# Narrow tiles at the start and at the end of an eight-core recurrent block, with warm-up products and a new order of loads

### Which function is being tuned?

```python
def _rglru(x, a_logit, Wx, bx, Wgx, bgx, Wga, bga, Wo, bo, reverse):
    x = x @ Wx + bx
    gate_x = sigmoid(x @ Wgx + bgx)
    a = sigmoid(x @ Wga + bga) * sigmoid(a_logit)
    xin = sqrt(1.0 - a * a) * (gate_x * x)
    h = _linear_scan(a, xin, reverse)          # h[t] = a[t] h[t-1] + xin[t]
    return h @ Wo + bo

def _L0_attn_ref(x, ...):
    xg = gelu(x)
    y = (_rglru(xg, fwd...) + _rglru(xg, bwd..., reverse=True)) / 2 + x
    return gelu(y) @ ld_W + ld_b + x

def _L0_ffn_ref(x, weights, scale, bias):
    w = (weights >= 0.0) * 2.0 - 1.0
    return clip(x @ w.T * scale + bias, -100, 100)

x = L0_attn_x
x = _layernorm(x + _L0_attn_ref(x, ...))
x = _layernorm(x + _L0_ffn_ref(x, ...))
```

### What was edited?

- Phases 1 and 2 forward take the first 1024 columns as four tiles of 256 and the rest as two of 512. The pieces of x lie ready in memory in that order (`xt`), 4 KB for each partition. Two tiles' outputs 0 to 3 come first, then outputs 4 to 7 of both in turn. Piece 1 is issued by ScalarE's queue; the waits that order the loads change with it.
- 26 products of zeros, and one small gelu, stand at the very start.
- The last stage has tiles of 512, 512, 512, 256 and 256 columns; two more rounds of the weave replace the head of the tail; the last rows use other PSUM banks, and the last normalised row a buffer of its own.
- The bias of the second product is added by VectorE (`biased`) and no longer by GpSimd, for all rows.

```diff
-    x_hbm = nc.dram_tensor("x", [D, S], F32, kind="ExternalInput")
+    x_hbm = nc.dram_tensor("x", [128, CH * S], F32, kind="ExternalInput")
+    xt_hbm = nc.dram_tensor("xt", [128, CH * S], F32, kind="ExternalInput")
...
-    def xs_ap(t, kk):
-        return f32v(16384 * (t % 3) + 4096 * kk, 1024)
-    def x_piece(t, kk):
-        return x_hbm.ap()[kk * 256:(kk + 1) * 256, t * 512:(t + 1) * 512].rearrange(
-            "(c p) s -> p c s", c=2)
+    XT = [(0, 256), (256, 256), (512, 256), (768, 256), (1024, 512), (1536, 512)]
+    def xs_ap(i):
+        return f32v(4096 * (i % 12), 1024)
+    def x_piece(i):
+        return xt_hbm.ap()[:, i * 1024:(i + 1) * 1024]
+    def piece_of(t, k):
+        return 2 * t + k // 4 if t < 4 else 8 + 4 * (t - 4) + k // 2
+    def xg_piece(i):
+        if i < 8:
+            c0, n, k0 = 256 * (i // 2), 4, 4 * (i % 2)
+        else:
+            c0, n, k0 = 1024 + 512 * ((i - 8) // 4), 2, 2 * (i % 4)
+        w = 1024 // n
+        return pair(a1[:, k0 * 2048:(k0 + n) * 2048], n)[:, :, c0:c0 + w], pair(xs_ap(i), n)
+    P2F = ([(0, o) for o in range(4)] + [(1, o) for o in range(4)] +
+           [(t, o) for o in range(4, CH) for t in range(2)] +
+           [(t, o) for t in range(2, 6) for o in range(CH)])
...
+    def cols(t):
+        return (512 * t, 512) if t < 3 else (1536 + 256 * (t - 3), 256)
+    def tile_of(j):
+        return (j // 4, j % 4) if j < 12 else (3 + (j - 12) // 2, j % 2)
     def x1v(j):
+        if j == NJ - 1:
+            return bfv(16384, 1024)
...
-        return 0 if j == 14 else 4
+        return 0 if j == 15 else 4
     def b7(i):
-        return 0 if i == 14 else 6
+        return 2 if i == 14 else 4 if i == 15 else 6
...
-        for t in range(NT):
-            for o in range(CH):
-                i = t * CH + o
-                if t == 0:
-                    e.wait_ge(d_wx[o], 16)
-                if i >= 8:
-                    e.wait_ge(s_xbf, i - 7)
-                for k in range(CH):
-                    if o == 0 and k % 2 == 0:
-                        e.wait_ge(s_xg, 4 * t + k // 2 + 1)
-                    mm = e.matmul(bank(i % 8),
-                                  a4[:, o * 1024 + k * 128: o * 1024 + (k + 1) * 128],
-                                  a1[:, k * 2048 + t * 512: k * 2048 + (t + 1) * 512],
-                                  start=k == 0, stop=k == CH - 1)
-                mm.then_inc(s_p2f, 1)
+        e.wait_ge(s_warm, 1)
+        for i in range(26):
+            e.matmul(bank(7), a3[:, 0:128], a3[:, 0:512], start=True, stop=True)
+        for i, (t, o) in enumerate(P2F):
+            c0, w = XT[t]
+            if t == 0:
+                e.wait_ge(d_wx[o], 16)
+            if i >= 8:
+                e.wait_ge(s_xbf, i - 7)
+            for k in range(CH):
+                if o == 0:
+                    e.wait_ge(s_xg, piece_of(t, k) + 1)
+                mm = e.matmul(bank(i % 8)[:, 0:w],
+                              a4[:, o * 1024 + k * 128: o * 1024 + (k + 1) * 128],
+                              a1[:, k * 2048 + c0: k * 2048 + c0 + w],
+                              start=k == 0, stop=k == CH - 1)
+            mm.then_inc(s_p2f, 1)
...
+            c0, w = cols(t)
             for k in ks:
                 c = 8192 * d + o * 1024 + k * 128
-                mm = e.matmul(ps, a4[:, c:c + 128],
-                              hv[:, k * 2048 + t * 512: k * 2048 + (t + 1) * 512],
+                mm = e.matmul(ps[:, 0:w], a4[:, c:c + 128],
+                              hv[:, k * 2048 + c0: k * 2048 + c0 + w],
...
-            t, jj = divmod(j, 4)
+            t, jj = tile_of(j)
+            w = cols(t)[1]
             if j == 0:
                 e.wait_ge(s_y, 6)
                 e.wait_ge(d_wld, 128)
-            else:
-                e.wait_ge(s_r1, min(j, 14))
+            elif j < 15:
+                e.wait_ge(s_r1, j)
             if jj == 0:
                 e.wait_ge(s_g2, 8 * (t + 1))
             for k in range(CH):
                 for c in range(2):
-                    mm = e.matmul(bank(b6(j) + c), g2(t)[:, k * 512 + jj * 128: k * 512 + (jj + 1) * 128],
+                    mm = e.matmul(bank(b6(j) + c), g2(t)[:, k * w + jj * 128: k * w + (jj + 1) * 128],
...
-            elif i == 14:
+            elif i < 14:
+                e.wait_ge(s_sc, i)
+            elif i == 15:
                 e.wait_ge(s_r1, 15)
-            else:
-                e.wait_ge(s_sc, min(i, 14))
...
+        for i in range(2):
+            u5(32 + 4 * i)
+            u5(33 + 4 * i)
+            u6(12 + i)
+            u5(34 + 4 * i)
+            u5(35 + 4 * i)
+            u7(11 + i)
         u6(14)
-        u7(12)
         u6(15)
         u7(13)
         u7(14)
...
+        e.memset(a3[:, 0:512], 0.0).then_inc(s_warm, 1)
...
-        for t in range(NT):
-            for o in range(CH):
-                e.wait_ge(s_p2f, t * CH + o + 1)
-                e.tensor_scalar_add(a2[:, o * 2048 + t * 512: o * 2048 + (t + 1) * 512],
-                                    bank((t * CH + o) % 8), vcol("bxf", o)).then_inc(s_xbf, 1)
+        for i, (t, o) in enumerate(P2F):
+            c0, w = XT[t]
+            e.wait_ge(s_p2f, i + 1)
+            e.tensor_scalar_add(a2[:, o * 2048 + c0: o * 2048 + c0 + w],
+                                bank(i % 8)[:, 0:w], vcol("bxf", o)).then_inc(s_xbf, 1)
...
-        def r2(i):
+        def biased(i):
+            e.wait_ge(s_sc, i + 1)
+            e.tensor_add(f_ap[i % 4], f_ap[i % 4], fbi).then_inc(s_fb, 1)
             e.wait_ge(s_fb, i + 1)
             e.tensor_scalar(f_ap[i % 4], f_ap[i % 4], 100.0, -100.0,
                             ALU.min, ALU.max).then_inc(s_cl, 1)
+        def summed(i):
             e.wait_ge(s_cl, i + 1)
             e.wait_ge(s_x1, i + 1)
             e.scalar_tensor_tensor(f_ap[i % 4], f_ap[i % 4], 1.0, x1v(i),
                                    ALU.mult, ALU.add, accum_out=st("sum2", i)).then_inc(s_r2, 1)
             e.wait_ge(s_r2, i + 1)
             e.tensor_scalar_mul(st("nm2", i), st("sum2", i), -1.0 / D).then_inc(s_n2, 1)
+        def r2(i):
+            biased(i)
+            summed(i)
...
+        for i in range(2):
+            y(32 + 4 * i)
+            r2(10 + i)
+            y(33 + 4 * i)
+            r1(12 + i)
+            y(34 + 4 * i)
+            y(35 + 4 * i)
+            x1(12 + i)
+            scaled(11 + i)
         r1(14)
-        scaled(12)
+        biased(12)
+        r1(15)
         x1(14)
-        r2(12)
-        r1(15)
+        summed(12)
+        x1(15)
         scaled(13)
-        x1(15)
         r2(13)
         scaled(14)
         r2(14)
...
+        e.dma_start(xs_ap(1), x_piece(1)).then_inc(d_x[1], 16)
         e.dma_start(vecs_sb.ap(), vecs_hbm.ap()).then_inc(d_vec, 16)
-        for t in range(NT):
-            for kk in range(4):
-                e.wait_ge(d_x[4 * t + kk], 16)
-                e.activation(pair(a1[:, kk * 4096:(kk + 1) * 4096])[:, :, t * 512:(t + 1) * 512],
-                             pair(xs_ap(t, kk)), AF.Gelu_apprx_tanh).then_inc(s_xg, 1)
+        e.wait_ge(s_warm, 1)
+        e.activation(x1v(2)[:, 0:8], a3[:, 0:8], AF.Gelu_apprx_tanh).then_inc(s_pre, 1)
+        e.wait_ge(s_pre, 1)
+        for i in range(16):
+            e.wait_ge(d_x[i], 16)
+            xg_out, xg_in = xg_piece(i)
+            e.activation(xg_out, xg_in, AF.Gelu_apprx_tanh).then_inc(s_xg, 1)
...
-            if j >= 3:
+            if 3 <= j < 15:
...
-        sq2(10)
-        sq1(12)
-        norm2(10)
-        sq1(13)
-        sq2(11)
+        for i in range(2):
+            gelu(32 + 4 * i)
+            sq2(10 + i)
+            gelu(33 + 4 * i)
+            sq1(12 + i)
+            gelu(34 + 4 * i)
+            gelu(35 + 4 * i)
+            norm2(10 + i)
         sq1(14)
-        norm2(11)
+        sq1(15)
         sq2(12)
-        sq1(15)
         norm2(12)
...
-        for t in range(NT):
-            if t == 1:
-                e.wait_ge(d_wx[3], 16)
-            if t == 2:
-                e.wait_ge(d_wx[7], 16)
-            if t == 3:
-                e.wait_ge(d_x[7], 16)
-                e.wait_ge(s_xg, 4)
-            for kk in range(4):
-                e.dma_start(pair(xs_ap(t, kk)), x_piece(t, kk)).then_inc(d_x[4 * t + kk], 16)
+        e.dma_start(xs_ap(0), x_piece(0)).then_inc(d_x[0], 16)
+        for i in range(2, 16):
+            if i == 2:
+                e.wait_ge(d_wx[0], 16)
+            if i == 4:
+                e.wait_ge(d_wx[4], 16)
+            if i == 6:
+                e.wait_ge(d_wx[5], 16)
+            if i >= 12:
+                e.wait_ge(s_xg, i - 11)
+            e.dma_start(xs_ap(i), x_piece(i)).then_inc(d_x[i], 16)
...
+            e.dma_start(xd_ap(u)[:, 0:w], x_hbm.ap()[:, (c0 // 512) * 4096 + o * 512 + c0 % 512:][:, 0:w]
...
-            if i < 6:
-                xd(20 + 2 * i)
-                xd(21 + 2 * i)
+            xd(20 + 2 * i)
+            xd(21 + 2 * i)
             xt(4 + i)
```

(79 more changed lines are left out.)

### Where does the old version spend its time?

How to read it: one execution, slowest core, us unless ns; L and a number is a source line. 1 busy time by engine, 2 the same in 40 slices (tenths; PEclk the granted TensorE clock), 3 DMA queues, 4 the chain that set the end, 5 groups by cost and what they waited for, 6 DMA issues and landing times.

```text
span 611.3 us, 7051 instructions; the slowest of 8 cores (606.1 to 611.3 us)
## 1 busy us (share of the span) xinstructions
PE 563.5 (92%) x2560; PEld 251.2 (41%) x2560; DVE 330.5 (54%) x284; ACT 281.9 (46%) x236; POOL 142.3 (23%) x189
## 2 busy tenths in 40 slices
PE   1869999999999999999999999999999999997950
PEld 0324444444444444444444444444444444443410
DVE  0314420000777667777777668465666566666851
ACT  2053012224677777767767773323333434333332
POOL 1107020000120000001000000335444445446542
PEclk9979999999999999999999999999999999999975
DMA  7999995001393223222332037944445454435321
GB/s 173 141 287 251 165 161 98 1 0 19 37 166 57 34 37 48 37 34 35 39 49 35 0 81 244 312 117 105 107 123 135 121 121 120 105 96 163 103 87 69
DMA packets 42306, 62.89 MB, mean 103 GB/s; under 512 B 19616, under 2 KB 19616, under 8 KB 42144
## 3 DMA queue, kind: packets, MB, share of 16 engines
q1 hardware_dynamic: 31760, 43.52, 25.6%
q0 software_dynamic: 10368, 18.88, 21.3%
q10 hardware_dynamic: 144, 0.04, 0.1%
HBM read 68.72 MB, written 8.39 MB: 126 GB/s over the span
## 4 chain that ended last, share of the span: by engine, by line
PE 83%; DMA 5%; DVE 4%; POOL 2%; issue 2%; ACT 2%; SPq 1%; DVEq 0%; POOLq 0%; ACTq 0%
PE psB L205 23%; PE psA L205 23%; PE psA L246 16%; PE psB L287 7%; PE psB L304 6%; DMA A<-x 4%; PE psA L196 4%; PE psB L196 3%; PE psB L246 2%; DVE A L418 2%; POOL A L789 1%; DVE A L436 1%; DMA A<-Wxf 1%; DVE A L410 1%; POOL stat_sb L776 1%
## 5 line engine op out<-in xcount | busy, mean ns | idle before, releaser
L205 PE MATMUL psA<-A 128*128 128x512 bf16 x640 | 141.4, 379 | 0.0
L205 PE MATMUL psB<-A 128*128 128x512 bf16 x640 | 141.4, 379 | 0.0
L246 PE MATMUL psA<-A 128*128 128x512 bf16 x448 | 100.8, 379 | 0.0
L205 PEld LDWEIGHTS psA<-A 128*128 128x128 bf16 x640 | 62.7, 98 | 75.4
L205 PEld LDWEIGHTS psB<-A 128*128 128x128 bf16 x640 | 62.6, 98 | 75.6
L375 DVE TENSOR_TENSOR A<-A 128x2048 f32<-128x2048 f32 x16 | 36.7, 2292 | 53.6 <-ACT A L543 53.6
L246 PEld LDWEIGHTS psA<-A 128*128 128x128 bf16 x448 | 43.8, 98 | 52.8
L304 PE MATMUL psB<-A 128*128 128x512 bf16 x240 | 57.0, 392 | 5.7 <-DMA A<-A 5.7
L553 ACT ACTIVATE A<-A,dvec_sb 128x512 bf16<-128x512 f32 x32 | 23.0, 721 | 78.2 <-DVE A L403 78.1
L370 DVE TENSOR_SCALAR A<-A,dvec_sb 128x2048 f32<-128x2048 f32 x16 | 20.6, 1285 | 71.1 <-ACT A L536 69.7
L287 PE MATMUL psB<-A 128*128 128x512 bf16 x240 | 54.2, 379 | 0.8 <-DVE A L410 0.8
(11 more groups left out here) (63 smaller groups left out, 506.6 us busy)
## 6 DMA issues: line engine op xcount, KB each, us to landing
A<-x SPq DMA_DIRECT2D x16, 512.0 KB, 11.1
A<-x SPq DMA_DIRECT2D x32, 256.0 KB, 4.4
A<-xn SPq DMA_DIRECT2D x16, 512.0 KB, 5.2
out<-A SPq DMA_DIRECT2D x16, 512.0 KB, 5.2
A<-Wffn SPq DMA_DIRECT2D x8, 512.0 KB, 9.6
A<-Wxf POOLq DMA_DIRECT2D x8, 256.0 KB, 8.1
A<-Wxb POOLq DMA_DIRECT2D x8, 256.0 KB, 18.1
A<-Wgxf POOLq DMA_DIRECT2D x8, 256.0 KB, 4.0
```

The costliest lines, as they stand in the source:

```text
L205: last = e.matmul(ps[:, t * 512:(t + 1) * 512], wt[:, k * 128:(k + 1) * 128], mv[:, k * 2048 + t * 512: k * 2048 + (t + 1) * 512], start=k ...
L246: mm = e.matmul(ps, a4[:, c:c + 128], hv[:, k * 2048 + t * 512: k * 2048 + (t + 1) * 512], start=d == 0 and k == 0, stop=d == 1 and k == C ...
```

### How long did it take before?

| | before |
|---|---|
| time, median of 3 | 613.44 us (613.15 to 613.52) |
| the profiled execution | 613.54 us, span 611.3 us |
| spans of the 8 cores | 606.1 to 611.3 us |
| TensorE busy | 563.5 us, 92% |
| VectorE, ScalarE, GpSimd busy | 54%, 46%, 23% |

### What did the forecast say?

TensorE was taken to bound the kernel's middle, with the change acting on head and tail: 611.3 - 9 - 66.5 + 10.4 + 39 = 585 us, 3 us for narrow products making a 588 us span, 2 us more for the time: 590, range 582 to 599.

### Faster or slower?

The edit saved 2.2% of the run time.

The changed kernel takes 599.46 us (598.67 to 600.9), the kernel before 613.48 us on the same chip: a ratio of 0.9775, 95% interval 0.9756 to 0.9795, or 13.8 us less by the ratio (14.0 by the medians). The forecast was 590 us, 23.5 us less, with a range of 582 to 599: the time is 0.5 us above the range. The spans of the eight cores are 593.0 to 599.1 us, against 606.1 to 611.3. Some executions run slower as a whole, with half of the chip's cores at a lower clock: the ratios leave them out, and the medians of the experiments contain a few, which moves them by less than 0.5 us.

What follows compares the result with a forecast made beforehand.

Steps and rivals of the forecast that it cites:

- The head gains 9 us: First product stage: needing only 2 MB of x and 4 MB of Wxf by about 29 us gains 9 us.
- total bytes over mean rate: Head: at about 240 GB/s, 2 MB of x and 4 MB of Wxf take 26 us, to about 29 us.
- The warm-up products remove part of the slow clock: Start of the head: warm-up products fall in idle time and remove part of TensorE's slow clock; no separate size given.
- After the last output tile 66.5 us become 39, and 10.4 us of work move in front: Tail: three of nine 16-product units move in front, 10.4 us; after the last narrow tile 39 us remain, not 66.5.
- The price of a row: Last rows: bias on VectorE takes about 1.15 us, cutting the 7.49 us loop; VectorE does some 5 us a row.
- 512 narrow products cost 3 us more: 512 products of 256 columns: 108 ns each by halving, against 98 ns weight load; 5 ns more each costs 3 us.
- The strongest case against: Narrow products take 160 ns, 27 us more, and VectorE falls behind in the last stage: 616 us; slower overall given 0.03.

### Why the forecast had the right side and was too large

Below, the head is the first product stage and the tail what follows the last output tile; a wide tile has 512 columns and a narrow one 256.

**The main cause of the gain is in the last stage, and it is two parts that need each other.** With the new head throughout, and as time below the kernel before (by the ratios, each to about 1.2 us):

| | bias on GpSimd | bias on VectorE |
|---|---|---|
| last tile 512 wide | 4.7 us | 7.8 us |
| last two tiles 256 wide | 3.1 us | 12.9 us |

The head with its order of loads gives 4.4 us (with the old head put back the kernel took 603.77 us instead of 599.32). Of the other 8 to 9 us the bias on VectorE gives 3 alone, the narrow tiles nothing alone, and both together 8.2.

The traces show where the two meet. With the bias on GpSimd a row's loop is sum, square, rstd and that addition, 7.48 us; narrow tiles brought the last product from 590.2 to 585.8 us, and the last row's addition still began at 595.0 (593.7 with wide tiles), because three rows had to pass the loop. With the bias on VectorE rows are 5.04 us apart, and the end follows the last row's addition by 13.5 us: in the changed kernel it begins at 585.54 of 599.1. Then it pays to have the last rows' products and normalisations earlier, which is what narrow tiles do: with wide ones VectorE came to the last row's addition at 588.50, 4.8 us later than with narrow ones in the kernel that differs by nothing else (583.68), and 1.17 us of that it stood still for the last product.

**"The head gains 9 us" failed: 3.4 us by the spans, 4.4 us by the runs.** This is one half of what the forecast missed. It let the first four pieces of x and all of Wxf arrive by 29 us, with TensorE following as they came, so that the 13.8 us of products for 512 columns were done by 31.5 us. They were done at 36.99 us on the slowest core. When TensorE could run without a gap, at 24.86 us, only 36 of those 128 narrow products were done: it had waited 5.0 us for x and 4.1 for Wxf, and the next 28 products took 5.14 us instead of 3.05 at the clock granted after those waits (0.66 in the stretch from 20 to 30 us). The 92 products that were left are 10.0 us of work, and with these 2.1 us they fill the time to 36.99. The sum had taken total bytes over mean rate, and had no price for the order in which they come and for the clock. The obvious cure didn't settle it: with x of the second tile issued at once, the waits moved from x to Wxf, 8.1 us, and the first stage ended at the same time in the profile (74.92 us in the mean of the cores, 74.79 without that edit), though the kernel took about 3 us less by the ratios; how much of the 9 us a better order would bring stays open. The Trainium skill, in "DMA: Bandwidth & Descriptors", section "Issuing engines are not separate DMA queues", says that transfers of all queues run on the same 16 engines and interleave. The trace agrees as far as it goes: the engines' busy share was 1.03 to 1.04 from 10 to 30 us, so an earlier x is a later Wxf.

**"The warm-up products remove part of the slow clock" failed on the slowest core, and it gave no time that the runs can tell.** Without them the ratio to the kernel before was 0.9780, and 0.9789 with them. On the slowest core of each the first real products ran at half speed, 3.57 and 3.53 us for 16; on cores where the gap before them was at most 1.3 us the warm-up did work (2.27 us for 16 behind a gap of 0.31), and the end came no earlier for it. The Trainium skill, in "TensorE: Matmul & The Clock Gate", section "What's actually happening", says that the throttled clock is the default and activity releases it; here, on the slowest core, the activity had ended 2.68 us before it was needed, and the products behind that gap ran at a granted clock of 0.53 and 221 ns, as slow as with none.

**"After the last output tile 66.5 us become 39, and 10.4 us of work move in front" failed by a unit's count and by 2.5 us.** This is the other half of the miss. Ten units of 16 products stood behind the last wide output tile and not nine, and six remain, so 13.8 us moved, 3.4 us more than forecast. What follows took 41.5 us and not 39. The tail gained 11.2 us where 17.1 were forecast. The forecast's 39 us were counted on VectorE; in the trace 1.9 us stand in the low clock of the product before the last (5.32 us instead of 3.45, at a granted clock of 0.68), and 1.0 us is ScalarE, which is still busy with the row before when the last row's sum is ready. No run separates these. The price of a row was right: the bias took 1.23 us on VectorE (forecast 1.15), rows came 5.04 us apart (forecast some 5).

**"512 narrow products cost 3 us more" was too careful.** They took 109 ns against 108, about half a microsecond in all. The strongest case against, that they are bound by their weight loads at 160 ns, didn't happen: 98 ns of load fit behind 109.

**Not foreseen: TensorE idles 1.8 us in the rounds of the narrow tiles**, where it had no wait before until the last output tile; it waits there for a normalised row's transfer, on all eight cores. The bias on VectorE is not the cause: with the bias back on GpSimd the two waits were 4.0 us, and with wide tiles and the bias on VectorE there was none before the last output tile. In the first narrow tile a row's turn comes every 10.4 us instead of 13.8 (its two output units are half as long), and the likely reading is that a row's way through VectorE, ScalarE and GpSimd doesn't keep up with that; no run tests it. With the narrow products' half microsecond and this, 2.4 us are lost between the head and the tail.

The sum of spans, slowest core against slowest core: 611.3 - 3.4 - 11.2 + 2.4 = 599.1 us. The forecast's was 611.3 - 9 - 17.1 + 3 = 588. So the side and both places of the gain were forecast rightly, and both sizes were too large: the head by 5.6 us, the tail by 5.9.

### What carries over to other kernels?

At the end of a pipeline two limits compete, the arrival of the last products and the loop that rows pass one after another. Write down both, and shorten the longer one first: here a finer last tile gave nothing while a 7.5 us loop through three engines stood behind it, and 5 us once that loop was 5. Count the units behind a point from the program's list, not from memory; one unit was 3.4 us here. Warm-up products have to end where the real ones begin, and loads set that: behind a gap of 2.68 us they had no effect here, and the stage that followed waited for its loads on every core. Look at all cores before a reading of the slowest is made a rule.

### What did the runs show of the hardware?

The normalising VectorE operation (128x1024, float32 to bf16) has two durations. GpSimd's and VectorE's lines of time in the changed kernel:

```profile
559.98 2.35 POOL L835 TENSOR_TENSOR A<-A 128x1024 f32<-128x1024 f32 x1
...
585.69 1.13 POOL L839 TENSOR_SCALAR stat_sb<-stat_sb 128x1 f32<-128x1 f32 x1 [3.91 <-ACT A L623]
```

```profile
560.19 2.69 DVE L460 TENSOR_SCALAR A<-A,stat_sb 128x1024 bf16<-128x1024 f32 x1 [1.35 <-POOL stat_sb L842]
...
569.62 0.81 DVE L460 TENSOR_SCALAR A<-A,stat_sb 128x1024 bf16<-128x1024 f32 x1
```

Beside a GpSimd addition of 128x1024 it took 2.69 us and ended at 562.88, 0.55 us after it; with GpSimd at rest it took 0.81 us. The other way round, a GpSimd operation on one column took 1.13 us beside VectorE's bias addition (585.54 to 586.77), and 0.19 us alone. The Trainium skill, in "SBUF — State Buffer", section "SBUF: two separate sides", tells of a pair of ports that GpSimd shares with VectorE operations of certain kinds as an exclusive lock, held for a whole instruction. These rows agree roughly: each of the two ends just behind the other engine's, though 0.55 us is less than the 0.81 that VectorE's operation takes alone. It has a price on both sides: moving the bias to VectorE put 1 us on several of GpSimd's small steps in the last rows.
